# A selective scan over sixteen chunks: all chunk bodies written out in place of ten bodies and a loop

## The chip, the cores and the metric

The kernel runs on one NeuronCore of a Trainium2 chip. The metric is the device time of one execution in microseconds. The engines have the profile's names: PE (matrix multiply) with PEld (its weight loads), DVE (vector), ACT (activation functions), POOL (general purpose) and SP, the queue that starts most transfers here. Each engine runs its own instruction stream, and the streams meet at semaphores.

## The reference

The reference applies two layers to an image `x` of shape (2, 512, 64, 64), each as `x = x + layer(group_norm(x))`. The first is a Mamba layer over L = 4096 tokens of width 512 with 1024 inner channels and 16 states for each; the second assigns each token softly to 1024 memory rows. The change lies in the first layer's selective scan:

```
def step(h, inp):
    u_t, d_t, b_t, c_t = inp
    dA = jnp.exp(d_t[..., None] * A)
    dBu = (d_t * u_t)[..., None] * b_t[:, None, :]
    h = dA * h + dBu
    y = jnp.einsum('bdn,bn->bd', h, c_t)
    return (h, y)
...
h0 = jnp.zeros((B, d, A.shape[1]), u.dtype)
_, ys = jax.lax.scan(step, h0, xs)
y = ys.transpose(1, 0, 2)
return y + u * D_skip
```

Around it stand a layer norm, an input projection, a short convolution and the projections for delta, B and C ahead, and a gate and an output projection behind.

## The kernel before

The kernel is a row of phases, each a block in which all engines run their own programs and meet at its end: setup, group norm, `front` (everything up to delta, u, z, B and C, written to a scratch tensor in DRAM), `scan`, a second group norm, `assign` (scores and sums of the second layer) and `readout`.

`scan` cuts the 2 x 4096 tokens into 16 chunks of 512 tokens, `g = b * NJ + j` with `NB` = 2 batches and `NJ` = 8 chunks of each. A chunk has `KD` = 8 blocks of 128 inner channels (index `i`), and a block 8 pairs (index `p`) of scans over 128 partitions. For one pair

- PE `fill` (L1169) forms delta * u * B in a three-slot PSUM `ring`, by 32 matmuls against diagonal matrices `diag`;
- ACT `decays` (L1092) takes exp(delta * A) twice, and ACT `keep_state` (L1060) saves the last column as the state for the next chunk;
- DVE `recur` (L1242) runs two scan instructions that give `hc`;
- POOL (L1047) multiplies `hc` by the C rows, kept in `c_rep`;
- PE `add_up` (L1179) sums over the states into `y_ps`, and once a block DVE `gate` (L1247) multiplies that by z.

Between these, PE projects the chunk before (`project`, L923) and turns B for the next chunk (`turn_b`, L1150), ACT builds the next chunk's `diag`, DVE takes statistics, and SP loads delta, u, z, B and C and stores the sum `x1`. The order on each engine is written out by hand in the five functions called `body`, one for each engine. `body(b, j, u, past, more)` writes one chunk: `u` is the parity of the chunk, which selects the double buffers, `past` lists the one or two chunks before it, `more` says whether another one follows.

`chunks` (L933) decides how often `body` is written and how it repeats, on each of the five engines:

```
body(b, 0, 0, [(b - 1, NJ - 1), (b - 1, NJ - 2)] if b else [], True)
body(b, 1, 1, [(b, 0), (b - 1, NJ - 1)] if b else [(b, 0)], True)
with eng.Fori(1, NJ // 2 - (b == NB - 1)) as jj:
    for u in range(2):
        j = 2 * jj + u
        body(b, j, u, [(b, j - 1), (b, j - 2)], True)
```

`eng.Fori` is a loop that the engine itself runs: a counter in a register, and a jump back at its foot. Batch 0 writes chunks 0 and 1 out and runs a two-chunk body three times (chunks 2 to 7). Batch 1 writes chunks 8 and 9 out, runs its two-chunk body twice (chunks 10 to 13) and writes 14 and 15 out. So ten bodies are written on each engine, and the loops jump back three times: from chunk 3 to 4, from 5 to 6 and from 11 to 12. Inside a loop `j` is a register, so every semaphore value and every DRAM address that depends on `g` is computed in registers, and a wait compares a semaphore with a register. In the bodies that are written out these are constants. `begun` (L890) drops a wait whose constant value is not positive.

Of the kernel before, what the change touches and what calls it, by code (L numbers as in the profile page):

```python
# [29 lines left out]
NB = 2  # L30
L = 64 * 64
T = 512
NJ = L // T
NG = NB * NJ
# [795 lines left out]
def scan(nc, keep, d):  # L830
# [12 lines left out]
    with ExitStack() as ctx:  # L843
# [40 lines left out]
        def pairs(g, i, p):  # L884
            return ALL * g + PAIRS * i + p + 1

        def summed(g, i, q):
            return 4 * (KD * g + i) + q + 1

        def begun(value):  # L890

            return not isinstance(value, int) or value > 0

        def x_in(sp, b, j, m):
            g = b * NJ + j
            sp.wait_ge(st_x1[m % 2], 32 * g + 16 * (m // 2) + 16)
            sp.dma_start(x_res[:, m % 2, :], x_view[b, j][:, m, :]).then_inc(s_x[m % 2], 16)

        def x1_out(sp, g, m):
            sp.wait_ge(s_res, KC * g + m + 1)  # L900
            sp.dma_start(d.x1[g][:, m, :], x_res[:, m % 2, :]).then_inc(st_x1[m % 2], 16)

        def add_x(pool, g, m):
            pool.wait_ge(s_x[m % 2], 32 * g + 16 * (m // 2) + 16)
            pool.wait_ge(s_o, KC * g + m + 1)
            nc.gpsimd.tensor_tensor(x_res[:, m % 2, :], x_res[:, m % 2, :], o_sb[:, m % 2, :], ALU.add).then_inc(s_sum, 1)
# [23 lines left out]
            dve.wait_ge(s_sum, KC * g + m + 1)  # L930
            nc.vector.bn_stats(keep.stats[:, b * KC + m, j, :], x_res[:, m % 2, :]).then_inc(s_res, 1)

        def chunks(eng, body, before=None):  # L933

            for b in range(NB):
                if before:
                    before(b)
                body(b, 0, 0, [(b - 1, NJ - 1), (b - 1, NJ - 2)] if b else [], True)
                body(b, 1, 1, [(b, 0), (b - 1, NJ - 1)] if b else [(b, 0)], True)
                with eng.Fori(1, NJ // 2 - (b == NB - 1)) as jj:  # L940
                    for u in range(2):
                        j = 2 * jj + u
                        body(b, j, u, [(b, j - 1), (b, j - 2)], True)
                if b == NB - 1:
                    body(b, NJ - 2, 0, [(b, NJ - 3), (b, NJ - 4)], True)
                    body(b, NJ - 1, 1, [(b, NJ - 2), (b, NJ - 3)], False)

        with ExitStack() as steps:
            w = Place(nc, steps, "sc")
# [12 lines left out]
            @block.sync  # L962
            def _(sp):
                def delta_in(g, i):
                    src = d.spill[g][:, i, DELTA, :].rearrange("(h p) t -> p h t", h=2)
                    for c in range(2):
                        sp.dma_start(delta[HALF * c:HALF * c + HALF, i % 2], src).then_inc(s_delta[i % 2], 16)

                def duz_in(g, i):
                    sp.dma_start(duz[:, i % 4], d.spill[g][:, i, DU:, :]).then_inc(s_duz[i % 4], 16)  # L970

                def c_in(g, q):
                    rows = d.bc[g][NS + 4 * q:NS + 4 * q + 4, :].rearrange("(r c a) t -> c a r t", c=2, a=1)
                    for c in range(2):
                        sp.dma_start(c_rep[HALF * c:HALF * c + HALF, 2 * q:2 * q + 2],
                                     rows[c].broadcast_to([HALF, 2, T])).then_inc(s_c[q], 16)

                def row_in(g):
                    sp.dma_start(b_row[:], d.bc[g][0:NS, :]).then_inc(s_row, 16)

                def c_next(g, q):
                    sp.wait_ge(s_acc, summed(g, KD - 1, q))
                    c_in(g + 1, q)

                def body(b, j, u, past, more):
                    g = b * NJ + j
                    for i in range(KD):
                        n = KD * g + i
                        if i + 1 < KD:
                            if begun(n):  # L990
                                sp.wait_ge(s_h, SCANS * n)
                            delta_in(g, i + 1)
                        if i == 0 and past:
                            c_next(g - 1, 3)
                        if i == 1 and not (isinstance(g, int) and g + 2 >= NG):
                            sp.wait_ge(s_bt, g + 2)
                            row_in(g + 2)
                        if i + 2 < KD or more:
                            ahead = (g, i + 2) if i + 2 < KD else (g + 1, i + 2 - KD)
                            if begun(n - 1):  # L1000
                                sp.wait_ge(s_yg, n - 1)
                            if i + 1 == KD:
                                sp.wait_ge(s_h, SCANS * n)
                            duz_in(*ahead)
                            if i + 1 == KD:
                                delta_in(g + 1, 0)
                        if i == 1 and past:
                            if len(past) > 1:
                                x1_out(sp, g - 2, 3)
                            x_in(sp, *past[0], 1)  # L1010
                        if i in (3, 5) and past:
                            x1_out(sp, g - 1, (i - 3) // 2)
                            x_in(sp, *past[0], (i + 1) // 2)
                        if i == 7:
                            if past:
                                x1_out(sp, g - 1, 2)
                            x_in(sp, b, j, 0)
                            if more:
                                c_next(g, 0)
                                c_next(g, 1)  # L1020
                                c_next(g, 2)

                for s in st_x1:
                    sp.sem_inc(s, 16)
                row_in(0)
                duz_in(0, 0)
                delta_in(0, 0)
                c_in(0, 0)
                duz_in(0, 1)
                for q in range(1, 4):  # L1030
                    c_in(0, q)
                sp.wait_ge(s_bt, 1)
                row_in(1)
                sp.dma_start(w_out[:], d.w_out).then_inc(s_w, 16)
                chunks(sp, body)

            @block.gpsimd
            def _(pool):
                def body(b, j, u, past, more):
                    g = b * NJ + j  # L1040
                    for i in range(KD):
                        for p in range(PAIRS):
                            q = p // 2
                            if i == 0 and p % 2 == 0:
                                pool.wait_ge(s_c[q], 32 * g + 32)
                            pool.wait_ge(s_st, pairs(g, i, p))
                            nc.gpsimd.tensor_tensor(hc[:, p], hc[:, p], c_rep[:, 2 * q:2 * q + 2, :], ALU.mult).then_inc(s_hp, 1)  # L1047
                            if p == 3 and i in (2, 4, 6) and past:
                                add_x(pool, g - 1, i // 2 - 1)
                            if p == 3 and i == 0 and len(past) > 1:  # L1050
                                add_x(pool, g - 2, KC - 1)

                chunks(pool, body)

            @block.scalar
            def _(act):
# [66 lines left out]

                keep_column(0)
                keep_turned(0, 0)
                chunks(act, body)
                for p in range(PAIRS - AHEAD, PAIRS):
                    keep_state(NG - 1, KD - 1, p)

# [1 line left out]
            def _(pe):  # L1131
# [85 lines left out]
                pe.wait_ge(s_col, 1)  # L1217
                turn(0, 0)
                fill(0, 0, 0, 0)
                chunks(pe, body)  # L1220
                add_up(NG - 1, KD - 1, 2)
                add_up(NG - 1, KD - 1, 3)

# [1 line left out]
            def _(dve):  # L1225
# [23 lines left out]
                def body(b, j, u, past, more):  # L1249
                    g = b * NJ + j  # L1250
                    for i in range(KD):
                        for p in range(PAIRS):
                            recur(g, i, p, 0)
                            if p == 4 and i:
                                gate(g, u, i - 1)
                            elif p == 4 and past:
                                gate(g - 1, 1 - u, KD - 1)
                            recur(g, i, p, 1)
                            if p == 3 and i in (3, 5, 7) and past:
                                statistics(dve, *past[0], i // 2 - 1)  # L1260
                            if p == 3 and i == 1 and len(past) > 1:
                                statistics(dve, *past[1], KC - 1)
# [3 lines left out]
                for n in range(NS):  # L1266
                    nc.vector.tensor_tensor(diag[:, 0, n], fold[:].rearrange("p (k d) -> p k d", k=1).broadcast_to([P, 4, HALF]),
                                            b_col[:, :, n:n + 1].broadcast_to([P, 4, HALF]), ALU.mult).then_inc(s_diag, 4)
                chunks(dve, body, before)
                gate(NG - 1, 1, KD - 1)  # L1270
                dve.wait_ge(s_yg, BLOCKS)

# [717 lines left out]
```

## Time and profile before

| what | value |
|---|---|
| three timed runs, median | 4826.04 us (4823.06 to 4826.55) |
| profiled execution, its own time | 4830.83 us |
| its span, first to last instruction | 4829.1 us |
| mean granted PE clock over the span | 0.981 |
| PE busy | 4546.0 us, 94% |
| DVE busy | 4099.6 us, 85% |
| POOL busy | 3365.3 us, 70% |
| ACT busy | 2968.9 us, 61% |
| instructions in the trace | 120025 |

The page of the profile gives for each engine the time in which it executes, its share of the span and its number of instructions; register, branch and semaphore instructions are not counted as busy. A group of instructions is shown by line, engine and operation, with its busy time, the mean of one instruction, and the idle time of the engine just before them with what ended it. The timeline view merges equal instructions that follow each other and gives the idle time before a row in brackets. The granted clock is the share of full speed that PE was given: 1.00 is 2.4 GHz, 0.50 is 1.2 GHz. "issue" as a cause means that the engine waited for nothing that the profile shows.

### The profile page before, as it was taken

The page shows a single profiled execution, that of the slowest core. Times are in us where ns is not written, and L with a number is a line of the kernel's source. Part 1 is how long each engine was busy: PE and PEld are TensorE (multiplying, and loading weights), DVE is VectorE, ACT ScalarE, POOL GpSimd, SP SyncE. Part 2 cuts the span into 40 slices and gives each one's busy share as a digit, 9 for nine tenths or more (in the row PEclk, how much of TensorE's full clock was granted, in tenths as well). Part 3 has the DMA queues.
Part 4 walks back from the last instruction along what each step waited for, and adds up shares of the span by engine and source line. Part 5 has one row for each costly group of instructions (what it writes and reads, how often), then busy time and mean ns, then how long its engine had stood idle before and what let it go on. Part 6 is the DMA issues. An engine that isn't in the chain of part 4 may idle for free. (4 is left out here: it accounts for less than half of the span.)

```text
span 4829.1 us, 120025 instructions
## 1 busy us (share of the span) xinstructions
PE 4546.0 (94%) x47164; PEld 2990.0 (62%) x47164; DVE 4099.6 (85%) x4361; ACT 2968.9 (61%) x6018; POOL 3365.3 (70%) x1679
## 2 busy tenths in 40 slices
PE   6999899995899999999999999999999899999999
PEld 5666666663555555555555555555555688888787
DVE  6888888877999999999999999999998677777332
ACT  2666666665777777777777777677765445553211
POOL 0666677664999999999999999999997222222000
PEclk9999999997999999999999999999999999999999
DMA  4344434335233323332333323332332111111453
GB/s 170 135 154 175 162 131 145 137 135 176 77 99 98 98 79 100 98 99 78 100 98 98 98 83 102 93 98 88 100 99 78 55 70 79 79 78 79 196 204 139
DMA packets 195579, 538.39 MB, mean 111 GB/s; under 512 B 15904, under 2 KB 15920, under 8 KB 186016
## 3 DMA queue, kind: packets, MB, share of 16 engines
q1 hardware_dynamic: 190144, 482.41, 30.2%
q0 software_dynamic: 4960, 49.25, 2.6%
q8 instruction: 346, 5.67, 0.5%
q14 instruction: 129, 1.06, 0.1%
HBM read 329.22 MB, written 202.38 MB: 110 GB/s over the span
## 5 line engine op out<-in xcount | busy, mean ns | idle before, releaser
L1047 POOL TENSOR_TENSOR sc_hc<-sc_hc,sc_c_rep 128x1024 f32<-128x1024 f32 x1024 | 2389.1, 2376 | 144.7 <-ACT sc_state L1060 115.7
L1242 DVE TENSOR_TENSOR_SCAN sc_hc<-l_m,sc_state,sc_ring 128x512 f32<-128x512 f32 x2048 | 2424.3, 1273 | 30.1 <-PE sc_ring L1169 24.4
L1092 ACT ACTIVATE l_m<-l1s_v,l_neg_a 128x512 f32<-128x512 f32 x2048 | 1351.4, 707 | 5.8 <-DMA l1s_v<-spill 5.4
L1169 PEld LDWEIGHTS sc_ring<-sc_diag,l1s_iota 64*64 64x64 f32 x32768 | 900.2, 133 | 474.6 <-issue 472.7
L1169 PE MATMUL sc_ring<-sc_diag,l1s_iota 64*64 64x128 f32 x32768 | 1045.9, 274 | 58.5 <-DVE sc_hc L1242 44.5
L1179 PE MATMUL sc_y_ps<-sc_hc,sc_fold 128*64 128x512 f32 x4096 | 937.4, 600 | 0.0
L1060 ACT ACTIVATE sc_state<-sc_hc 128x2 f32<-128x2 f32 x1024 | 207.0, 202 | 632.3 <-DVE sc_hc L1242 631.2
L1179 PEld LDWEIGHTS sc_y_ps<-sc_hc,sc_fold 128*64 128x64 f32 x4096 | 271.9, 137 | 485.2 <-issue 466.8
L1512 POOL TENSOR_TENSOR l_count<-l_count,as_oh 128x1024 f32<-128x1024 f32 x64 | 182.5, 2851 | 507.7 <-DVE as_oh L1706 507.7
L923 PE MATMUL sc_o_ps<-l_et,l_sums 128*128 128x512 f32 x960 | 469.0, 611 | 5.2 <-ACT sc_b_col L1070 5.2
L71 PE MATMUL fr_mm<-fr_xn_hi,l0f_w_in_hi 128*128 128x512 f32 x1024 | 437.0, 427 | 26.7 <-DVE fr_delta L708 11.8
L393 POOL TENSOR_TENSOR fr_du<-fr_du,fr_r 128x512 f32<-128x512 f32 x120 | 168.6, 1405 | 373.3 <-ACT fr_du L468 373.3
L72 PE MATMUL fr_mm<-fr_xn_hi,l0f_w_in_lo 128*128 128x512 f32 x1024 | 411.9, 402 | 0.0
L73 PE MATMUL fr_mm<-fr_xn_lo,l0f_w_in_hi 128*128 128x512 f32 x1024 | 411.3, 402 | 0.0
L699 DVE SCALAR_TENSOR_TENSOR fr_acc<-fr_xr,l0f_conv_w,fr_acc 128x512 f32<-128x512 f32 x384 | 290.3, 756 | 13.7
L1076 ACT ACTIVATE sc_diag<-sc_fold,sc_b_col 128x64 f32<-128x64 f32 x960 | 299.8, 333 | 0.0
L71 PEld LDWEIGHTS fr_mm<-fr_xn_hi,l0f_w_in_hi 128*128 128x128 f32 x1024 | 198.4, 194 | 112.3 <-ACT fr_e L457 41.7
L923 PEld LDWEIGHTS sc_o_ps<-l_et,l_sums 128*128 128x128 f32 x960 | 166.0, 193 | 141.4 <-issue 134.8
L72 PEld LDWEIGHTS fr_mm<-fr_xn_hi,l0f_w_in_lo 128*128 128x128 f32 x1024 | 197.5, 193 | 57.6 <-issue 13.1
L73 PEld LDWEIGHTS fr_mm<-fr_xn_lo,l0f_w_in_hi 128*128 128x128 f32 x1024 | 196.8, 192 | 48.0
L71 PE MATMUL as_sc_ps<-l1s_mt_hi,as_v_hi 128*128 128x512 f32 x512 | 207.6, 405 | 2.8 <-issue 2.3
L1831 ACT ACTIVATE ro_e_hi<-l_et 128x4096 fp32r<-128x4096 f32 x15 | 54.5, 3632 | 250.4 <-PE ro_o_ps L73 246.9
(194 smaller groups left out, 6437.3 us busy)
## 6 DMA issues: line engine op xcount, KB each, us to landing
sc_duz<-spill SPq DMA_DIRECT2D x128, 768.0 KB, 5.9
l1s_v<-spill SPq DMA_DIRECT2D x256, 256.0 KB, 4.0
spill<-fr_z SPq DMA_DIRECT2D x64, 512.0 KB, 2.8
spill<-fr_u SPq DMA_DIRECT2D x32, 1024.0 KB, 9.9
spill<-fr_du SPq DMA_DIRECT2D x32, 1024.0 KB, 4.3
spill<-fr_delta SPq DMA_DIRECT2D x32, 1024.0 KB, 6.5
sc_c_rep<-bc SPq DMA_DIRECT2D x128, 256.0 KB, 4.3
soft<-l_et SPq DMA_DIRECT2D x16, 2048.0 KB, 6.2
```

The lines of the kernel that those rows point to most:

```text
L71: nc.tensor.matmul(out, lhs[0], rhs[0], start=start, stop=False)
L72: nc.tensor.matmul(out, lhs[1], rhs[0], start=False, stop=False)
L73: return nc.tensor.matmul(out, lhs[0], rhs[1], start=False, stop=stop)
L699: last = nc.vector.scalar_tensor_tensor(acc[:, m % 2, :], xr[:, slot, i:i + T], keep.conv_w[:, m, i:i + 1], acc[:, m % 2, :], ALU.mult, AL ...
L923: done = nc.tensor.matmul(o_ps[:], w_out[:, i, m * P:(m + 1) * P], yg[:, u, i, :], start=(i == 0), stop=(i == KD - 1))
L1047: nc.gpsimd.tensor_tensor(hc[:, p], hc[:, p], c_rep[:, 2 * q:2 * q + 2, :], ALU.mult).then_inc(s_hp, 1)
L1060: nc.scalar.activation(state[:, i, 2 * p:2 * p + 2], hc[:, p, :, T - 1], ACT.Copy).then_inc(s_st, 1)
L1076: nc.scalar.activation(diag[:, u, n, k, :], fold[:], ACT.Copy, scale=b_col[:, k, n:n + 1]).then_inc(s_diag, 1)
L1092: nc.scalar.activation(da[:, p % 4, r, :], delta[:, i % 2, p % 2, :], ACT.Exp, scale=keep.neg_a[:, c:c + 1]).then_inc(s_da, 1)
L1169: done = nc.tensor.matmul(to[:, :, k::4], dut[rows, i % 2, k, HALF * h:HALF * h + HALF], diag[rows, u, 4 * q + c:4 * q + 4:2, k, :], start ...
L1179: done = nc.tensor.matmul(y_ps[HALF * h:HALF * h + HALF, :], fold[:], hc[:, 2 * q + h, r, :], start=False, stop=(q == 3 and r == 1), skip_ ...
L1242: nc.vector.tensor_tensor_scan(hc[:, p, r, :], da[:, p % 4, r, :], ring[:, SLOT[at], r::2], state[:, i, 2 * p + r:2 * p + r + 1], ALU.mult ...
```

## The change

`chunks` no longer takes an engine and no longer loops. It calls `body` sixteen times in Python, so that all sixteen chunks are written out on each engine and `g`, `b` and `j` are numbers everywhere. `past` and `more` have the values that they had. The five callers pass no engine. Nothing else differs; lines behind `chunks` move up by 7.

```diff
-        def chunks(eng, body, before=None):
-
-            for b in range(NB):
-                if before:
+        def chunks(body, before=None):
+
+            for g in range(NG):
+                b, j = divmod(g, NJ)
+                if before and j == 0:
                     before(b)
-                body(b, 0, 0, [(b - 1, NJ - 1), (b - 1, NJ - 2)] if b else [], True)
-                body(b, 1, 1, [(b, 0), (b - 1, NJ - 1)] if b else [(b, 0)], True)
-                with eng.Fori(1, NJ // 2 - (b == NB - 1)) as jj:
-                    for u in range(2):
-                        j = 2 * jj + u
-                        body(b, j, u, [(b, j - 1), (b, j - 2)], True)
-                if b == NB - 1:
-                    body(b, NJ - 2, 0, [(b, NJ - 3), (b, NJ - 4)], True)
-                    body(b, NJ - 1, 1, [(b, NJ - 2), (b, NJ - 3)], False)
+                body(b, j, g % 2, [divmod(n, NJ) for n in (g - 1, g - 2) if n >= 0], g + 1 < NG)
...
-                chunks(sp, body)
+                chunks(body)
...
-                chunks(dve, body, before)
+                chunks(body, before)
```

The calls on POOL, ACT and PE change like that on SP.

On PE, before, at the foot of batch 0's loop (`sc_ring` is the ring that `fill` writes, `sc_y_ps` the sum that `add_up` writes; ISA and REGISTER_ALU rows set registers for waits):

```order
L1169 MATMUL sc_ring<-sc_diag,l1s_iota 64x2x64 x16
L1158 ISA
L1160 REGISTER_ALU
L1162 REGISTER_ALU
L1169 MATMUL sc_ring<-sc_diag,l1s_iota 64x2x64 x16
L1179 MATMUL sc_y_ps<-sc_hc,sc_fold 64x512 x8
L940 REGISTER_ALU
L940 COMPARE_AND_BRANCH
```

On PE, now, at the step from chunk 3 to chunk 4, which was that loop's first jump back:

```order
L1162 MATMUL sc_ring<-sc_diag,l1s_iota 64x2x64 x32
L1172 MATMUL sc_y_ps<-sc_hc,sc_fold 64x512 x8
L1162 MATMUL sc_ring<-sc_diag,l1s_iota 64x2x64 x32
L1143 MATMUL sc_o_ps<-keep_ident,sc_b_row 128x16 x4
L923 MATMUL sc_o_ps<-l_et,l_sums 128x512 x2
```

The matmuls follow each other as in the loop; the register rows, the compare and the jump are gone.

On DVE, before, in the loop's body around the first gate of a chunk (`sc_hc` is what the scans write, `l_et` what the gate writes):

```order
L1242 SCALAR_TENSOR_TENSOR sc_hc<-l_m,sc_state,sc_ring 128x512 [waits sc_da_done] x2
L1237 REGISTER_ALU
L1238 ISA [waits sc_dbu_done]
L1241 REGISTER_ALU [waits sc_da_done]
L1242 SCALAR_TENSOR_TENSOR sc_hc<-l_m,sc_state,sc_ring 128x512 [waits sc_hc_summed]
L1246 ISA
L1247 TENSOR_TENSOR l_et<-sc_y_ps,sc_duz 128x512 [waits sc_hc_summed]
L1242 SCALAR_TENSOR_TENSOR sc_hc<-l_m,sc_state,sc_ring 128x512 [waits sc_da_done]
```

On DVE, now, at the same place of a chunk that was a loop's pass before:

```order
L1235 SCALAR_TENSOR_TENSOR sc_hc<-l_m,sc_state,sc_ring 128x512 [waits sc_da_done,sc_dbu_done]
L1235 SCALAR_TENSOR_TENSOR sc_hc<-l_m,sc_state,sc_ring 128x512 [waits sc_da_done]
L1235 SCALAR_TENSOR_TENSOR sc_hc<-l_m,sc_state,sc_ring 128x512 [waits sc_hc_summed,sc_da_done,sc_dbu_done]
L1240 TENSOR_TENSOR l_et<-sc_y_ps,sc_duz 128x512 [waits sc_hc_summed]
L1235 SCALAR_TENSOR_TENSOR sc_hc<-l_m,sc_state,sc_ring 128x512 [waits sc_da_done]
```

The waits are the same ones; they stand on the scan itself instead of on register instructions ahead of it.

## Rows read from the trace of the kernel before

**Rows 1.** The page: busy shares, and the scan's group of instructions.

```profile
PE 4546.0 (94%) x47164; PEld 2990.0 (62%) x47164; DVE 4099.6 (85%) x4361; ACT 2968.9 (61%) x6018; POOL 3365.3 (70%) x1679
...
L1242 DVE TENSOR_TENSOR_SCAN sc_hc<-l_m,sc_state,sc_ring 128x512 f32<-128x512 f32 x2048 | 2424.3, 1273 | 30.1 <-PE sc_ring L1169 24.4
```

**Rows 2.** Tile sc_state: durations in ns (min/median/max), first and last start in us.

```profile
L1242 DVE TENSOR_TENSOR_SCAN sc_hc<-l_m,sc_state,sc_ring x2048: 1248/1271/1331, 1160.4 to 3710.1; 128x512 f32<-128x512 f32 x187
```

**Rows 3.** Busy time by stretch: length, PE, PEld, DVE, ACT, POOL, clock, DMA share, GB/s.

```profile
2428.00:2586.00 158.00, 155.24 (x2406) 88.00 (x2404) 157.47 (x142) 117.72 (x278) 154.03 (x69) 1.00 0.32 95
```

**Rows 4.** Timeline of DVE: first gates of chunks 2, 3, 8, 9, 14.

```profile
1492.00 0.69 DVE L1247 TENSOR_TENSOR l_et<-sc_y_ps,sc_duz 128x512 f32<-128x512 f32 x1 [0.43 <-PE sc_y_ps L1179]
...
1650.12 0.69 DVE L1247 TENSOR_TENSOR l_et<-sc_y_ps,sc_duz 128x512 f32<-128x512 f32 x1 [0.43 <-PE sc_y_ps L1179]
...
2452.12 0.69 DVE L1247 TENSOR_TENSOR l_et<-sc_y_ps,sc_duz 128x512 f32<-128x512 f32 x1 [0.17 <-PE sc_y_ps L1179]
...
2610.15 0.69 DVE L1247 TENSOR_TENSOR l_et<-sc_y_ps,sc_duz 128x512 f32<-128x512 f32 x1 [0.34 <-PE sc_y_ps L1179]
...
3407.65 0.69 DVE L1247 TENSOR_TENSOR l_et<-sc_y_ps,sc_duz 128x512 f32<-128x512 f32 x1 [0.34 <-PE sc_y_ps L1179]
```

**Rows 5.** Timeline of DVE, step from chunk 3 to 4, up to its gate.

```profile
1797.15 4.83 DVE L1242 TENSOR_TENSOR_SCAN sc_hc<-l_m,sc_state,sc_ring 128x512 f32<-128x512 f32 x4 [0.34 <-issue]
...
1804.91 2.45 DVE L1242 TENSOR_TENSOR_SCAN sc_hc<-l_m,sc_state,sc_ring 128x512 f32<-128x512 f32 x2 [2.94 <-PE sc_ring L1169]
...
1810.60 2.45 DVE L1242 TENSOR_TENSOR_SCAN sc_hc<-l_m,sc_state,sc_ring 128x512 f32<-128x512 f32 x2 [3.23 <-PE sc_ring L1169]
...
1814.94 0.69 DVE L1247 TENSOR_TENSOR l_et<-sc_y_ps,sc_duz 128x512 f32<-128x512 f32 x1 [0.43 <-PE sc_y_ps L1179]
```

**Rows 6.** Timeline of DVE: first gates of chunks 5, 6, 11, 12.

```profile
1973.05 0.69 DVE L1247 TENSOR_TENSOR l_et<-sc_y_ps,sc_duz 128x512 f32<-128x512 f32 x1 [0.44 <-PE sc_y_ps L1179]
...
2136.01 0.69 DVE L1247 TENSOR_TENSOR l_et<-sc_y_ps,sc_duz 128x512 f32<-128x512 f32 x1 [0.44 <-PE sc_y_ps L1179]
...
2926.35 0.69 DVE L1247 TENSOR_TENSOR l_et<-sc_y_ps,sc_duz 128x512 f32<-128x512 f32 x1 [0.44 <-PE sc_y_ps L1179]
...
3091.52 0.69 DVE L1247 TENSOR_TENSOR l_et<-sc_y_ps,sc_duz 128x512 f32<-128x512 f32 x1 [0.33 <-PE sc_y_ps L1179]
```

**Rows 7.** Waits of DVE, 2116 to 2137, then 3070 to 3092 us: total, times, longest.

```profile
DVE sc_hc L1242 <- PE sc_ring L1169: 4.4, 3, 3.0
...
DVE sc_hc L1242 <- issue: 0.2, 1, 0.2
...
DVE sc_hc L1242 <- PE sc_ring L1169: 6.9, 2, 3.9
DVE sc_hc L1242 <- ACT l_m L1092: 0.4, 1, 0.4
```

**Rows 8.** Timeline of PE, step from chunk 3 to 4, then from 7 to 8.

```profile
1798.27 1.31 PE L1169 MATMUL sc_ring<-sc_diag,l1s_iota 64*64 64x128 f32 x36 [0.43 <-issue]
1802.71 1.97 PE L1169 MATMUL sc_ring<-sc_diag,l1s_iota 64*64 64x128 f32 x28 [3.14 <-issue]
...
1805.67 3.73 PE L923 MATMUL sc_o_ps<-l_et,l_sums 128*128 128x512 f32 x4 [0.39 <-ACT sc_b_col L1070]
...
2444.60 1.98 PE L923 MATMUL sc_o_ps<-l_et,l_sums 128*128 128x512 f32 x4 [0.31 <-ACT sc_b_col L1070]
```

**Rows 9.** Busy time by stretch, columns as in rows 3.

```profile
1803.00:1809.00 6.00, 5.61 (x36) 3.00 (x30) 2.45 (x2) 3.61 (x9) 2.66 (x2) 0.50 0.01 3
```

**Rows 10.** Instruction queue, 1954 to 2112, then 2428 to 2586 us: packets, MB, share.

```profile
q8 instruction: 19, 0.31, 0.8%
...
q8 instruction: 19, 0.31, 0.9%
```

**Rows 11.** Waits of PE, 3850 to 4829 us: total, times, longest; the first of four.

```profile
PE ro_o_ps L71 <- DVE ro_e_lo L1867: 4.1, 1, 4.1
```

**Rows 12.** Timeline of POOL, step from chunk 7 to 8.

```profile
2445.25 7.03 POOL L1047 TENSOR_TENSOR sc_hc<-sc_hc,sc_c_rep 128x1024 f32<-128x1024 f32 x3 [1.36 <-DMA sc_c_rep<-bc]
```

More of the change, by code:

```diff
@@ L1051, in body @@
                                 add_x(pool, g - 2, KC - 1)
-                chunks(pool, body)
+                chunks(body)
             @block.scalar
@@ L1125, in _ @@
                 keep_turned(0, 0)
-                chunks(act, body)
+                chunks(body)
                 for p in range(PAIRS - AHEAD, PAIRS):
@@ L1219, in _ @@
                 fill(0, 0, 0, 0)
-                chunks(pe, body)
+                chunks(body)
                 add_up(NG - 1, KD - 1, 2)
```

## The prediction

> **What bounds the kernel now.** I read the page's busy shares first: over the whole span PE is the busiest engine at 94% and DVE has 85% [rows 1]. A share over the whole span mixes phases, so I next took the scan phase by itself. Its scans start from 1160.4 to 3710.1 us [rows 2], 53% of the span. In a stretch of 158 us of it, about one chunk, DVE is busy for 157.5 us, PE for 155.2, POOL for 154.0, ACT for 117.7 [rows 3]. So in the scan DVE sets the pace, with PE and POOL 2 to 3% behind it. The reader is to see one thing in these rows: nothing that only frees PE, ACT, POOL or SP there can shorten a chunk, and what can be gained is the time in which DVE stands idle. The page puts the same in one row: 2048 scan instructions, 2424.3 us busy, and only 30.1 us of idle time ahead of them, 24.4 of it released by PE's `ring` [rows 1].
>
> So the next question is where these 30 us lie. I read DVE's timeline and took one landmark that comes once a chunk: the first `gate` (L1247, writing `l_et`) of each chunk. Its start times give each chunk's length. Chunk 2 to 3 is 1650.12 - 1492.00 = 158.12 us, 8 to 9 is 2610.15 - 2452.12 = 158.03 us [rows 4]. Chunk 3 to 4 is 1814.94 - 1650.12 = 164.82 us [rows 4, 5], 5 to 6 is 2136.01 - 1973.05 = 162.96 us, 11 to 12 is 3091.52 - 2926.35 = 165.17 us [rows 6]. These three are the places where a loop goes round: batch 0's loop runs its two bodies three times (chunks 2-3, 4-5, 6-7), batch 1's twice (10-11, 12-13). From the gate of chunk 2 to that of chunk 14 there are twelve chunks, 3407.65 - 1492.00 = 1915.65 us [rows 4]; without the three long ones 1422.70 us are left for nine, 158.08 each. Loop entries, loop exits and steps between written-out bodies are among these nine.
>
> What happens there is seen on PE. After the branch PE runs 36 of the 64 matmuls of its first two fills, then idles for 3.14 us with "issue" as the cause: no semaphore explains it. Next it takes 3.73 us for the four projections [rows 8] that take 1.98 us at the written-out boundary between chunks 7 and 8 [rows 8]. The granted clock in those 6 us is 0.50 [rows 9], the 1.2 GHz level; it fell after PE's idle stretch. DVE then waits twice for a ring that comes late, 2.94 and 3.23 us [rows 5]; at the two other edges PE's ring costs DVE 4.4 and 6.9 us [rows 7]. I take the hole for the new piece of program arriving late after a jump. The trace names a DMA queue "instruction", and it moves 19 packets (0.31 MB) in a chunk inside a loop, just as in a written-out chunk [rows 10]: the loop's program is brought in again on every pass, whichever way it is written.
>
> **The change, part by part.** It removes five passes' loop ends, three of which jump back, on each of five engines. It removes register arithmetic and waits against registers in ten chunks. It adds six bodies of program. No engine instruction, transfer or semaphore moves past another; the order pieces ahead show that.
>
> *Back edges.* With a chunk of 158.03 us in place of each long one: 164.82 - 158.03 = 6.79, 162.96 - 158.03 = 4.93, 165.17 - 158.03 = 7.14. Together 18.86 us. This counts PE's hole, the half clock behind it and DVE's second wait in one, as they show on DVE, so nothing is counted twice. The lower bound is the idle time that PE's ring alone causes, 2.94 + 3.23 + 4.4 + 6.9 = 17.5 us [rows 5, 7]. I take the chunk lengths, as a written-out boundary with the very same work is their nearest row.
>
> The Trainium skill (Advanced Engine Details and Errata, Control Flow Timing) gives a compare-and-branch about 108 ns; by that page alone the three jumps would be worth an estimated 0.3 us and the sum would be 0.3 instead of 18.86. The trace disagrees in what a jump costs all told, 4.93 to 7.14 us.
>
> *Register waits.* DVE has two or three register rows for each pair in the loop bodies and none in the written ones. Their price is the difference in chunk length. The nine chunks of usual length take 1422.70 us, against 9 x 158.03 = 1422.27: 0.43 us in all. The register work lies under DVE's running scans; on ACT, POOL and SP it lies in idle time (ACT is busy 117.7 us of 158).
>
> *More program.* Six more bodies are read from memory. Since the looped chunk already moves 19 packets of program, as the written-out one does, I cost this at nothing. What hides it is that the next piece is there before PE needs it; were that cover gone, each newly written chunk could pay what a back edge pays, which is a rival below.
>
> *What lies behind.* Phases after the scan also loop: the assignment goes round three times on PE and the readout six. Their program stands at other places now. The view of waits for PE from 3850 to 4829 us has no "issue" in it at all, its largest entry being 4.1 us for DVE [rows 11]. The bounds for these nine edges are nothing and 9 x (0.43 + 3.14) = 32 us, by the first edge's two "issue" holes [rows 8]. I take nothing: nine edges in this trace, all free. Nothing can be gained from them either.
>
> *What is late next.* With the holes gone, DVE is busy for 157.5 of 158 us in every chunk, and what stays is its wait of 0.43 us ahead of the gate [rows 4]. POOL's wait for the reloaded C rows at a chunk's start, 1.36 us, is there at the written-out boundary too [rows 12] and lies inside 158.03.
>
> Sum: 18.86 + 0.43 = 19.3 us. The scan's end moves by that, and all later phases begin at the scan's end, so the span moves with it. The profiled execution took 4830.83 us (span 4829.1, 1.7 around it), which becomes 4811.5. It is 4.8 us above the median of the three timed runs, 4826.04; from the median it is **4806.7 us**, 0.40% less. A measurement of this kernel can tell about 0.2%, 9.7 us, from no change, so faster means below 4816.4.
>
> **The rivals.**
> - *Only PE's missing program goes, the rest belongs to the chunk boundary* (the reload of the C rows, say, or the clock). PE's "issue" holes at the first edge are 0.43 + 3.14 = 3.57 us [rows 8]; three such are 10.7, less what DVE never felt of the first 0.43, about 9.4. Time 4816.6, within 0.2%. For it: DVE's second wait, 3.23 us, comes when PE's program is back. Against it: the boundary between chunks 8 and 9 has the same reload and none of the loss. Chance 0.04.
> - *The jump is cheap and the loss sits elsewhere.* Then only the small waits that name no PE matmul go: 0.34 us [rows 5], 0.2 and 0.4 us [rows 7], 0.9 in all, and the time is 4825.1. Against it: all three long chunks, and no other, follow a jump. This is the outcome to which the page's 108 ns would lead. Chance 0.03.
> - *Slower: program read for the first time is late.* A loop's second pass could find its program nearer to hand than a fresh copy. Six chunks (4 to 7, 12 and 13) are second or third passes now. If each newly written one loses what a back edge loses on average, 18.86 / 3 = 6.3 us, that is 37.7 us for 18.9 gained: 4826.0 + 18.8 = 4844.8. It decides from 3.2 us for each such chunk (19.3 / 6). Against it: equal program traffic in both kinds of chunk [rows 10], and 158.03 us for chunk 8 to 9, whose program had never run before. Chance 0.03.
> - *Slower: a later loop's jump becomes visible.* Above 2.1 us on each of the nine edges the gain is gone; at 32 us the time is 4839. Chance 0.01.
>
> **How the numbers follow.** My forecast has 0.89. Its own range comes from the gain's two sizes, 17.5 and 19.3 us, and from how far executions of one kernel lie apart here, 4.8 us between the profiled one and the median: 4806.7 - 4.8 = 4801.9 and 4826.04 - 17.5 + 4.8 = 4813.3. I give 4801 to 4814. That leaves out the other cases, 0.11 together, and the tails. Faster 0.89; within 0.2% 0.04 + 0.03 = 0.07; slower 0.03 + 0.01 = 0.04.
>
> **What would show it.** In the new profile every chunk from gate to gate should be 158.0 us, those from 3 to 4, 5 to 6 and 11 to 12 too. DVE's idle time ahead of its scans should fall from 30.1 to about 12 us, the part that PE's ring releases from 24.4 to about 7, what is left being the start-up of chunk 0. PE's granted clock should be 1.00 in all chunks, and no "issue" hole above 0.5 us should stand ahead of its fills after the first chunk. The program's queue should still move 19 packets a chunk. A long chunk at a place that had none, or a later phase that grew, would prove me wrong; so would the three long chunks staying long.

## The result and the profile after

The changed kernel takes 4807.2 us (median of six runs, 4796.91 to 4809.38), beside 4827.81 us for the kernel before (six runs, 4823.06 to 4832.04). The ratio is 0.9955, with a 95% interval of 0.9944 to 0.9965: faster by 17 to 27 us. The profiled execution took 4806.76 us, its span is 4805.1 us.

On the page of the kernel after, DVE's idle time ahead of its scans has fallen to 11.7 us, and the part that PE's ring releases to 7.1 us ([rows 1]: 30.1 and 24.4). Lines behind `chunks` have moved up by 7.

```profile
PE 4532.6 (94%) x47164; PEld 2985.2 (62%) x47164; DVE 4100.0 (85%) x4361; ACT 2967.6 (62%) x6018; POOL 3361.6 (70%) x1679
...
L1235 DVE TENSOR_TENSOR_SCAN sc_hc<-l_m,sc_state,sc_ring 128x512 f32<-128x512 f32 x2048 | 2419.1, 1257 | 11.7 <-PE sc_ring L1162 7.1
```

DVE's timeline of the kernel after, the first gates of chunks 2 to 6, 11, 12 and 14:

```profile
1488.86 0.69 DVE L1240 TENSOR_TENSOR l_et<-sc_y_ps,sc_duz 128x512 f32<-128x512 f32 x1 [0.34 <-PE sc_y_ps L1172]
...
1646.89 0.69 DVE L1240 TENSOR_TENSOR l_et<-sc_y_ps,sc_duz 128x512 f32<-128x512 f32 x1 [0.34 <-PE sc_y_ps L1172]
...
1804.91 0.69 DVE L1240 TENSOR_TENSOR l_et<-sc_y_ps,sc_duz 128x512 f32<-128x512 f32 x1 [0.34 <-PE sc_y_ps L1172]
...
1962.93 0.69 DVE L1240 TENSOR_TENSOR l_et<-sc_y_ps,sc_duz 128x512 f32<-128x512 f32 x1 [0.34 <-PE sc_y_ps L1172]
...
2120.95 0.69 DVE L1240 TENSOR_TENSOR l_et<-sc_y_ps,sc_duz 128x512 f32<-128x512 f32 x1 [0.34 <-PE sc_y_ps L1172]
...
2911.07 0.69 DVE L1240 TENSOR_TENSOR l_et<-sc_y_ps,sc_duz 128x512 f32<-128x512 f32 x1 [0.34 <-PE sc_y_ps L1172]
...
3069.09 0.69 DVE L1240 TENSOR_TENSOR l_et<-sc_y_ps,sc_duz 128x512 f32<-128x512 f32 x1 [0.34 <-PE sc_y_ps L1172]
...
3385.13 0.69 DVE L1240 TENSOR_TENSOR l_et<-sc_y_ps,sc_duz 128x512 f32<-128x512 f32 x1 [0.34 <-PE sc_y_ps L1172]
```

Chunks 3 to 4, 5 to 6 and 11 to 12 are now 158.02 us each, where they were 164.82, 162.96 and 165.17 [rows 4 to 6]. From the gate of chunk 2 to that of chunk 14 the scan takes 3385.13 - 1488.86 = 1896.27 us, 19.38 less than before.

PE's timeline of the kernel after, at the step from chunk 3 to 4 (compare [rows 8]):

```profile
1794.52 1.98 PE L1162 MATMUL sc_ring<-sc_diag,l1s_iota 64*64 64x128 f32 x64
1796.42 0.65 PE L1143 MATMUL sc_o_ps<-keep_ident,sc_b_row 16*128 16x16 f32 x4
1797.38 1.98 PE L923 MATMUL sc_o_ps<-l_et,l_sums 128*128 128x512 f32 x4 [0.31 <-ACT sc_b_col L1063]
```

The 64 fills run in one piece, and the four projections take 1.98 us. Busy times by stretch of the kernel after (length, PE, PEld, DVE, ACT, POOL, clock, DMA share, GB/s), a whole chunk and the six microseconds around that step, show DVE at 157.3 of 158 us and a granted clock of 1.00, where [rows 9] has 0.50:

```profile
1790.00:1948.00 158.00, 155.17 (x2415) 88.01 (x2408) 157.31 (x142) 117.74 (x278) 153.91 (x69) 1.00 0.32 95
...
1796.00:1802.00 6.00, 5.69 (x96) 3.55 (x90) 6.00 (x6) 4.28 (x10) 3.73 (x3) 1.00 0.43 102
```

The instruction queue of the kernel after, 1790 to 1948 us, moves 19 packets in a chunk as before [rows 10]; and PE's waits from 3820 to 4805 us, behind the scan, still have no "issue" among them; the first of four is

```profile
q8 instruction: 19, 0.31, 0.8%
```

```profile
PE ro_o_ps L71 <- DVE ro_e_lo L1860: 4.1, 1, 4.1
```

The two profiled spans differ by 24.0 us, of which the twelve chunks give 19.38. The other 4.6 us lie ahead of chunk 2 and behind chunk 14, and are looked at in the last experiment.

### The profile page after: what moved, and what is told of

Same layout as the page of the kernel before. It is cut to its first block and busy times, and to the rows that moved or that the text cites. A ratio compares the mean times of both kernels' runs of the same rounds, so it can differ in the third digit from the quotient of the medians.

```text
span 4805.1 us, 115630 instructions
## 1 busy us (share of the span) xinstructions
PE 4532.6 (94%) x47164; PEld 2985.2 (62%) x47164; DVE 4100.0 (85%) x4361; ACT 2967.6 (62%) x6018; POOL 3361.6 (70%) x1679
## 5 line engine op out<-in xcount | busy, mean ns | idle before, releaser
L1235 DVE TENSOR_TENSOR_SCAN sc_hc<-l_m,sc_state,sc_ring 128x512 f32<-128x512 f32 x2048 | 2419.1, 1257 | 11.7 <-PE sc_ring L1162 7.1
```

Source lines behind the costliest of these rows:

```text
L1235: nc.vector.tensor_tensor_scan(hc[:, p, r, :], da[:, p % 4, r, :], ring[:, SLOT[at], r::2], state[:, i, 2 * p + r:2 * p + r + 1], ALU.mult ...
```

## The experiments

**Loops on PE alone, and loops on all others.** Both versions of `chunks` stand in the kernel; in the first PE takes the looping one, in the second the other four engines do.

```diff
-                chunks(body)
+                looped(pe, body)
```

> Loops on PE alone; SP, POOL, ACT and DVE are written out. Theory (the loss is PE's program arriving late after a jump, with the half clock and DVE's second wait behind it): all of the loss comes back, chunks 3 to 4, 5 to 6 and 11 to 12 are 163 to 166 us, the others 158.0, and the time is that of the written-out kernel plus 17 to 20 us, about 4826. Rival (register waits and jumps of all engines share the loss): less than half of it comes back, the time is below 4816.

Measured: 4827.93 us (11 runs), ratio to the kernel before 1.0000 (0.9991 to 1.0009). All of the loss is back, a little more than the 17 to 20 us that were expected. DVE's gates around the first jump, then PE there:

```profile
1650.06 0.69 DVE L1255 TENSOR_TENSOR l_et<-sc_y_ps,sc_duz 128x512 f32<-128x512 f32 x1 [0.34 <-PE sc_y_ps L1187]
...
1814.64 0.69 DVE L1255 TENSOR_TENSOR l_et<-sc_y_ps,sc_duz 128x512 f32<-128x512 f32 x1 [0.34 <-PE sc_y_ps L1187]
```

```profile
1797.89 1.31 PE L1177 MATMUL sc_ring<-sc_diag,l1s_iota 64*64 64x128 f32 x36 [0.15 <-DVE sc_hc L1250]
1802.34 1.56 PE L1177 MATMUL sc_ring<-sc_diag,l1s_iota 64*64 64x128 f32 x28 [3.14 <-issue]
...
1804.80 3.78 PE L923 MATMUL sc_o_ps<-l_et,l_sums 128*128 128x512 f32 x4 [0.31 <-ACT sc_b_col L1078]
```

The chunk is 164.58 us; the two other long ones are 165.60 and 166.06. The hole stands after 36 matmuls as in the kernel before, and the slow projections follow it.

> PE written out; SP, POOL, ACT and DVE loop as before. Theory (PE alone): no long chunk, at most 0.5 us of idle time on DVE at a jump, time 4807 to 4810. Rival (jumps of the other engines cost too): chunks 3 to 4, 5 to 6 and 11 to 12 over 160 us, time 4813 to 4820.

Measured: 4804.63 us (five runs), under the range that was expected; ratio 0.9955 (0.9942 to 0.9968). No chunk is long. What the loops on the other four engines cost DVE between 1400 and 3400 us is one row of its waits, and chunks inside loops that are a little longer (gates of chunks 2 and 7):

```profile
DVE sc_hc L1250 <- issue: 0.9, 3, 0.4
```

```profile
1495.62 0.69 DVE L1255 TENSOR_TENSOR l_et<-sc_y_ps,sc_duz 128x512 f32<-128x512 f32 x1 [0.44 <-PE sc_y_ps L1187]
...
2286.11 0.69 DVE L1255 TENSOR_TENSOR l_et<-sc_y_ps,sc_duz 128x512 f32<-128x512 f32 x1 [0.43 <-PE sc_y_ps L1187]
```

That is 790.49 us for five chunks, 158.10 each, against 158.02 written out. So the two kernels split the change: the jumps of PE carry its gain, and everything on the other four engines together some 0.08 us a chunk, or 0.8 us in ten.

**Loops of one pass.** Five loops of one pass each take the place of two loops of three and two.

```diff
-                with eng.Fori(1, NJ // 2 - (b == NB - 1)) as jj:
-                    for u in range(2):
+                for one in range(1, NJ // 2 - (b == NB - 1)):
+                    with eng.Fori(one, one + 1) as jj:
+                        for u in range(2):
```

> Five loops of one pass each in place of two loops of three and two passes: registers and waits against registers stay in ten chunks on all engines, nothing jumps back. Theory: as the written-out kernel but for 0.4 us, 4807 to 4809, every chunk 158.0 to 158.2 us. Rival (the register arithmetic is what was removed): as the kernel before, 4826, spread over the ten chunks at 2 us each.

Measured: 4801.27 us (five runs), under the range that was expected; ratio 0.9949 (0.9936 to 0.9961), chunks of 158.00 to 158.03 us. It says less than it was meant to: a loop of one pass has a known counter, and the program built from it waits on constants. Left of each loop, on each engine, are one instruction that sets the counter and, at its foot, a count and a compare-and-branch that falls through (78 to 83 ns on PE), and they cost nothing that can be seen. What registers cost is read from the pair above instead: nothing on PE (158.02 us a chunk inside PE's loops), 0.08 us a chunk on the others.

**Short jumps on PE.** The written-out kernel, with 48 jumps back, three at the head of each chunk, over a single increment of a semaphore that nobody waits for.

```diff
+                    with pe.Fori(0, 4):
+                        pe.sem_inc(s_free, 1)
                     for i in range(KD):
```

> The written-out kernel, with a loop of four passes around one semaphore increment on PE at the head of each chunk: 48 jumps back to program that has just run. Theory (what costs is program that is not at hand, not the jump): PE has 2.8 us to spare in a chunk and hides them, time within 3 us of the written-out kernel, 4805 to 4810. Rival (every jump makes PE wait for its program): at 3.6 us a jump 170 us more, 4980; at the 4.9 us of the cheapest loop end 235 us more.

Measured: 4807.43 us (six runs), ratio 0.9958 (0.9946 to 0.9970), the same as without them. PE's waits of this kernel from 1400 to 3400 us have no "issue" in them, all three rows being

```profile
PE sc_y_ps L1132 <- DVE l_et L1242: 16.6, 38, 0.4
PE sc_ring L1162 <- DVE sc_hc L1237: 14.2, 13, 1.1
PE sc_o_ps L923 <- ACT sc_b_col L1063: 4.1, 13, 0.3
```

A jump to program that has just run is free here. The trace also has the jumps themselves, each with its shortest, median and longest time in ns; PEldq is PE's instruction stream, DVEq that of DVE. First `short_jumps`, then the kernel before:

```profile
L1178 PEldq COMPARE_BRANCH  x64: 76/214/362, 1147.9 to 3522.5; - x64
```

```profile
L940 DVEq COMPARE_BRANCH  x5: 55/62/74, 1793.6 to 3393.1; - x5
...
L940 PEldq COMPARE_BRANCH  x5: 83/3667/3830, 1794.3 to 3393.8; - x5
```

The shortest on PE are those that fall through, 16 of 64 and two of five. A short jump back takes 0.21 us, each of PE's three far ones, from a loop's foot to its head, 3.67 to 3.83 us, and those of DVE, as of ACT, POOL and SP, 0.04 to 0.07 us. So PE does wait at a far jump; how much of that wait costs time, the next experiment shows.

**PE's program moved by 40 and by 80 places.** The kernel before, loops and all, with increments on PE ahead of the scan, where PE waits for B.

```diff
+                for _ in range(80):
+                    pe.sem_inc(s_free, 1)
                 turn_b(0)
```

> The kernel before, with 40 semaphore increments on PE ahead of the scan's first instruction, where PE waits for B anyway: they only move PE's program by 40 places. Theory (program comes in pieces of 16.4 KB, one packet of the instruction queue, and PE stalls where the piece that holds the jump's target ends): the hole comes 20 matmuls sooner, after 16 instead of 36 matmuls at the first two jumps and after 5 instead of 25 at the third, and is some 0.6 us longer; time 4826 to 4832. Rival (the hole has nothing to do with where the program lies): still after 36, 36 and 25 matmuls.

Measured: 4825.93 us (12 runs), ratio 0.9998 (0.9988 to 1.0008). PE's timeline at the first jump, at the second and at the third:

```profile
1792.68 0.73 PE L1169 MATMUL sc_ring<-sc_diag,l1s_iota 64*64 64x128 f32 x17 [0.80 <-DVE sc_hc L1244]
1796.58 2.83 PE L1169 MATMUL sc_ring<-sc_diag,l1s_iota 64*64 64x128 f32 x47 [3.17 <-issue]
...
1800.39 3.78 PE L923 MATMUL sc_o_ps<-l_et,l_sums 128*128 128x512 f32 x4 [0.40 <-ACT sc_b_col L1070]
...
2116.75 0.73 PE L1169 MATMUL sc_ring<-sc_diag,l1s_iota 64*64 64x128 f32 x17 [0.40 <-issue]
2120.39 2.84 PE L1169 MATMUL sc_ring<-sc_diag,l1s_iota 64*64 64x128 f32 x47 [2.92 <-issue]
...
2124.20 1.99 PE L923 MATMUL sc_o_ps<-l_et,l_sums 128*128 128x512 f32 x4 [0.40 <-ACT sc_b_col L1070]
...
3069.85 0.44 PE L1169 MATMUL sc_ring<-sc_diag,l1s_iota 64*64 64x128 f32 x5
3073.96 3.67 PE L1169 MATMUL sc_ring<-sc_diag,l1s_iota 64*64 64x128 f32 x59 [3.67 <-issue]
```

The hole has moved to 17 matmuls at the first two jumps and to 5 at the third; 16 and 5 were expected. A matmul has a weight load beside it, so 19 or 20 matmuls are 38 to 40 places. The longer hole that was expected is not clear: the three long chunks are 166.36, 163.07 and 165.92 us, 2.4 us more in all than [rows 4 to 6], while the time does not change. At the second jump the hole is nearly that of the first, but the projections run at full clock: the granted clock is 0.85 over the ten microseconds behind the hole, where it is 0.53 at the first jump, and the chunk is 3.29 us shorter.

> The same with 80 increments, more than the about 77 instructions that are left in the target's piece. Theory: the target now lies at the start of a piece, PE has some 250 instructions before the next one, and that arrives before PE needs it (PE would need it over 5 us after it starts again; it came 4.4 us after): the hole is gone or under 1 us, the long chunks shrink to 158.0 to 160, time 4807 to 4814 with all loops and jumps still there. Rival (the jump or the registers cost by themselves): no change, 4826 to 4830.

Measured: 4810.14 us (six runs), ratio 0.9958 (0.9943 to 0.9972). All loops, registers and jumps of the kernel before are there, and its loss is not. PE at the first jump:

```profile
1795.50 3.65 PE L1179 MATMUL sc_y_ps<-sc_hc,sc_fold 128*64 128x512 f32 x16
1799.33 1.98 PE L1169 MATMUL sc_ring<-sc_diag,l1s_iota 64*64 64x128 f32 x64 [0.17 <-issue]
1801.24 0.65 PE L1150 MATMUL sc_o_ps<-keep_ident,sc_b_row 16*128 16x16 f32 x4
1802.28 1.98 PE L923 MATMUL sc_o_ps<-l_et,l_sums 128*128 128x512 f32 x4 [0.40 <-ACT sc_b_col L1070]
```

Only 0.17 us of "issue" is left, the projections run at full clock again, and the chunks that follow jumps are 158.33, 158.61 and 158.46 us, 1.1 us over three other looped chunks of 158.10. The three far jumps take nearly as long as in the kernel before:

```profile
L940 PEldq COMPARE_BRANCH  x5: 83/3346/3697, 1795.6 to 3377.5; - x5
```

The first of them runs from 1795.62 to 1798.97 us, under the 16 matmuls of the row at 1795.50 that PE still had to do. So the wait of the jump itself is hidden almost whole, with and without the increments. What costs time in the kernel before is a later wait of PE, 36 or 25 matmuls behind the jump, and that one has gone.

The packets of the instruction queue fit both waits. At all twelve far jumps in the traces of `before`, `before_again`, `pe_loops` and `shift40`, the jump ends 1.3 to 1.4 us after the end of a packet; the next packet starts 1.2 to 2.5 us after the jump's end, and the hole ends 1.3 to 1.7 us after the end of that one. In `before` these are, at the first jump, a packet that ends at 1796.59 us, the jump's end at 1797.96, a packet from 1800.02 to 1801.24 and the end of the hole at 1802.71.

**The other phases written out.** Front, assign and readout loop too; `all_out` writes out all of them beside the scan, `front_out` and `tail_out` a part each.

```diff
-                with eng.Fori(1 - b, NJ - 1) as j:
-                    main(b, j, lambda n: (b, j + n), False)
+                for j in range(1 - b, NJ - 1):
+                    main(b, j, lambda n, b=b, j=j: (b, j + n), False)
```

> The written-out kernel with the loops of front, assign and readout written out as well, on all engines. Theory (their jumps show no hole on PE, which has an issue wait of 0.8 us in all there): as the written-out kernel within 0.2%, 4797 to 4812. Rival (their jumps cost something that the waits put down to other causes): at 2 us for each of the 11 jumps of front and 9 behind the scan 40 us less, 4765.

> The written-out scan with front written out too; assign and readout loop. Theory (what all_out won beyond the written-out scan, 4796 against 4807, lies in front, whose chunks vary from 61 to 69 us between executions): 4794 to 4800, front's end some 7 us sooner than in the written-out kernel. Rival (all_out's lead is chance or lies behind the scan): 4803 to 4810.

> The written-out scan with assign and readout written out too; front loops. Theory: as the written-out kernel, 4797 to 4810, since PE shows no issue wait behind the scan. Rival (all_out's lead lies behind the scan): 4794 to 4798.

Measured: `all_out` 4795.67 us (six runs, 4795.47 to 4799.18), ratio 0.9934 (0.9922 to 0.9947); `front_out` 4800.9 us, 0.9947 (0.9934 to 0.9961); `tail_out` 4804.1 us, 0.9953 (0.9939 to 0.9967). `all_out` has the lowest median of all kernels here, slightly below what was expected of it, but its interval still touches that of the written-out scan; `front_out` is slightly above what was expected, and by the intervals neither `front_out` nor `tail_out` is apart from the written-out scan. The runs themselves say more. On the chip on which these two and the changed kernel were timed, the five of `front_out` (4799.40 to 4802.45 us) lie below all five of the changed kernel (4802.65 to 4808.77), by 3.5 us in the medians, while those of `tail_out` (4801.11 to 4807.15) overlap them. So front's loops probably cost some 3 us. The traces do not show where: front ends at 1149.6 us in `front_out`'s trace and at 1151.7 in `all_out`'s (DVE's first scan), but in kernels whose front loops it ends anywhere from 1149.2 to 1163.4 us, with the same program ahead of the scan.

**Both kernels once more.**

> The kernel before once more, one look: how much of the difference of the two profiled executions outside chunks 2 to 14 (1.1 us ahead of the scan, 2.0 in chunks 0 and 1, 1.5 behind chunk 14) is there between two executions of one kernel. Theory (none of it is the change): these three stretches differ by as much between two executions of the kernel before. The long chunks are 162 to 167 us again.

> The changed kernel once more, beside the two others on one chip: 4797 to 4810, ratio to the kernel before 0.994 to 0.997; every chunk between chunks 2 and 14 again 158.0 us. A rival that puts the result down to chance would have it above 0.998.

Measured: the kernel before took 4829.01 us, with long chunks of 164.71, 164.89 and 165.14 us. The kernel after took 4804.43 us (five runs), ratio 0.9956 (0.9942 to 0.9970), and every chunk between 2 and 14 is 158.01 to 158.04 us again. Between its two traces the kernel before differs by 2.7 us at the first scan (1160.4 and 1157.8), by 1.0 us from there to the gate of chunk 2 and by 1.9 us behind that of chunk 14. So pieces of the size of the 4.6 us outside the twelve chunks come and go between executions of one kernel, and no part of them has to be the change.

## Why the prediction was right

- *DVE sets the pace of the scan, and only its idle time can be won.* Borne out, though PE and POOL are 1.5 and 2.2% behind DVE in [rows 3], not 2 to 3: DVE is at 157.3 us of 158 in the looped places too, and 30.1 - 11.7 = 18.4 us of idle time ahead of its scans went.
- *The back edges, 18.86 us.* Borne out, and the place is right: all of it is on PE (`pe_loops`, `others_loop`). Against chunks of 158.02 us the three were 6.80, 4.94 and 7.15 us too long, 18.9 together. A size varies from one execution to the next: the second edge cost 4.94 us in the trace that I read, 164.89 - 158.02 = 6.9 in `before_again`, and the three together cost 20.7 us there and 22.2 in `pe_loops`.
- *The cause, a piece of program that comes late.* Right, but the prediction did not say which piece. PE's far jump waits too, 3.34 to 4.11 us in the five traces with such jumps, and nearly all of that lies under matmuls still to be done. The hole comes later, where the piece that holds the jump's target ends: 40 places move it by 38 to 40, and with the target at the start of a piece it goes, while the jumps still last 3.35 to 3.70 us (`shift40`, `shift80`). The Trainium skill (Runtime: NRT & Kernel Launch, Instruction fetch mechanics) says that program is fetched in 16 KiB blocks, in sequence, and that a taken branch out of the window waits for its block. The trace agrees: a packet of the instruction queue is 0.31 MB / 19 = 16.3 KB, and a far jump takes 3.34 us or more where a short one takes 0.21. The wait that sets the time here is the one for the next piece.
- *Half clock and second wait counted with the hole.* Right as a sum: without the hole both go (`shift80`, granted clock 1.00 from 1797 to 1815 us). No run separates them cleanly, but `shift40` has a pair. Its first two holes, with the idle time just ahead of them, are 0.80 + 3.17 and 0.40 + 2.92 us, 0.65 apart, and their chunks are 3.29 us apart. By an estimate from these figures the slower clock makes some 2.6 of the 8.3 us that the first jump costs.
- *Register waits, 0.43 us, under running scans.* The size is about right, the reason only in part: they are not quite hidden. On the four engines other than PE they take 0.08 us of each looped chunk, 0.8 us in ten; the 0.43 us are those of six chunks, and three more chunks have theirs inside the back edges.
- *More program at no cost; later loops unharmed.* Borne out: 19 packets a chunk, 158.02 us for chunks never run before, no "issue" on PE behind the scan.
- *Sum.* 19.3 us was forecast, the twelve chunks gave 19.38. The medians differ by 20.6 us, within the interval of 17 to 27. That the forecast of 4806.7 us stands 0.5 us from the measured median is in part luck: it started from the median of three runs, 1.8 us below that of six, and took a gain 1.3 us smaller than the measured one. With the edges of `before_again` in place of those read, it would have been 1.8 us lower.

The rivals fall one by one. That only PE's holes would go is refuted by the projections and by DVE's second wait, which went too. That the loss sits elsewhere and the jump costs only itself would have left the time where it was. The Trainium skill (Advanced Engine Details and Errata, Control Flow Timing) gives a compare-and-branch about 108 ns. The trace agrees in the order of size for a jump of PE that falls through (76 to 83 ns) or goes back to program at hand (0.21 us, `short_jumps`); a jump to program that has to be brought in takes 3.67 to 3.83 us in the trace before, and the chunk behind it loses 4.94 to 7.15 us. Late program on first reading would have shown as long chunks among those newly written, and there is none.

## What to carry to other kernels

Before pricing a loop on an engine, compare one pass that follows the jump back with one that doesn't, on the engine that sets the pace; the difference holds every consequence at once, and here it gave the gain between the two traces to 0.1 us. It is worth taking from more than one trace, as the same edge cost 4.9 us in one and 6.9 in another. PE's jump back cost far more than its instructions here because PE ran out of the piece of program that holds the jump's target, after 36 or 25 matmuls, before the next piece was there. Written-out code avoids that, but so does a loop whose first instruction lies early in a piece (80 increments ahead of the scan did it here). PE also came back from most of these holes at the 1.2 GHz level (granted clock 0.50 in [rows 9]), so that holes of 2.3 to 3.9 us made chunks 4.9 to 8.3 us longer.

## What was not expected

- Moving PE's program by 80 places won back 18.3 us by the medians (4828.44 to 4810.14) without removing a single jump: where the program lies counts by itself.
- In that kernel PE still spends 3.35 to 3.70 us in each of its three far jumps. A long wait of the instruction stream cost next to nothing there, because PE had matmuls left to do.
- Front's end varies by 14 us, from 1149.2 to 1163.4, over the traces of the kernels whose front loops, leaving aside the two with increments at the scan's start. That is about as much as the timed runs of one kernel differ.
